# Routing's running sums as scans, GpSimd's additions held until the routing is made, and row sends at even distances

### Which function is being tuned?

```python
xn = layernorm(x)
c_q, c_kv = xn @ W_DQ + b_DQ, xn @ W_DKV + b_DKV                 # 32 wide
q = [c_q @ W_UQ + b_UQ, c_q @ W_QR + b_QR]                        # per head 128 + 32
k = [c_kv @ W_UK + b_UK, xn @ W_KR + b_KR]                        # the last part shared by the heads
attn = softmax(q @ k.T / sqrt(160)) @ (c_kv @ W_UV + b_UV)
top_w, top_idx = top_k(xn @ gate_w, 2); top_w = softmax(top_w)
y_e = gelu(xn @ w1[e] + b1[e]) @ w2[e] + b2[e]                    # e of 8, hidden width 512
out = x + attn @ W_O + b_O + sum(top_w[k] * y_of(top_idx[k]) for k in range(2))
```

### What was edited?

The counts are made in unit 3 and not in unit 8. The running sum of each expert's counts over the 32 row tiles is one scan that reads PSUM (eight scans), and the sum over the experts one scan, in place of copies and shifted additions. VectorE's routing steps are spread over units 4 to 10, and not 9 to 19. GpSimd waits for the end of the routing before unit 4's addition. The 64 sends stand at units 18 + 1.7 i, and not two in every three units from 24 on; ScalarE starts the load of a stage two units ahead and not three.

```diff
--- before.py
+++ after.py
@@ -41,7 +41,9 @@
 ADDED = 6
 STAGED = 4
 ROW = D + 2
-DISPATCH_AT = 24
+DISPATCH_AT = 18
+
+ROUTED_BY = 4
 PARTED = 4
 W2_ROW = FT * D + FT + 1
 NOWHERE = TOPK * NTOK
@@ -77,7 +79,7 @@
     b, s = u // BLOCK, u % BLOCK
     use = {1: ("query", b + 1, 3), 3: ("sums", b - 1, 0), 5: ("bias", b + 1, 0), 7: ("query", b + 2, 0),
            10: ("max", b + 1, 0), 11: ("query", b + 2, 1), 13: ("out", b - 2, 0), 15: ("query", b + 2, 2)}.get(s)
-    if u == 8:
+    if u == 3:
         use = ("counts", 0, 0)
     if u == UNITS - 1:
         use = ("out", NBLOCKS - 2, 0)
@@ -118,6 +120,9 @@
 
 FETCH_AT = {EXPERTS_AT + 2: (2, 0), EXPERTS_AT + 6: (3, 0), EXPERTS_AT + 14: (2, 1), EXPERTS_AT + 18: (3, 1),
             EXPERTS_AT + 40: (0, 0), EXPERTS_AT + 46: (1, 0), EXPERTS_AT + 56: (0, 1), EXPERTS_AT + 62: (1, 1)}
+
+
+SEND_AT = [DISPATCH_AT + i * 17 // 10 for i in range(NT * TOPK)]
 
 
 AUX_BEFORE = {use: n for n, use in enumerate(aux_uses())}
@@ -520,13 +525,14 @@
             for u in range(UNITS):
                 if u == EXPERTS_AT:
                     send_tiles()
+                if u == ROUTED_BY:
+                    pool.wait_ge(routed, 1)
                 if is_added(u):
                     add_probs(u)
                 if u >= BLOCK and u % BLOCK == 14:
                     scale_context(u // BLOCK - 1)
-                at = u - DISPATCH_AT
-                if at >= 0 and at % 3 < TOPK and at // 3 < NT:
-                    dispatch(at // 3 * TOPK + at % 3)
+                if u in SEND_AT:
+                    dispatch(SEND_AT.index(u))
                 if u in FETCH_AT:
                     fetch(*FETCH_AT[u])
 
@@ -658,9 +664,8 @@
                     bias_out(use[1])
                 if use and use[0] == "sums":
                     sums_out(use[1])
-                at = u + 3 - DISPATCH_AT
-                if at >= 0 and at % 3 == 0 and at // 3 < NT:
-                    load_stage(at // 3)
+                if u + 2 in SEND_AT[::TOPK]:
+                    load_stage(SEND_AT.index(u + 2) // TOPK)
                 if u < 0:
                     beside(u + LEAD)
 
@@ -799,7 +804,7 @@
             def over_e(v):
                 return v.unsqueeze(2).to_broadcast([P, NT, E])
             one_hot = [rt(0), rt(1)]
-            work, rest, both, pre, tot_a, tot_b = (rt(i) for i in range(2, 8))
+            work, rest, both, pre, _, up_to = (rt(i) for i in range(2, 8))
             small = rt(8, 3 * NT)
             best = [small[:, 0:NT], small[:, NT:2 * NT]]
             pick = small[:, 2 * NT:3 * NT]
@@ -818,10 +823,6 @@
                 link(dve.tensor_tensor(te(work), te(work), fall, ALU.mult))
                 link(dve.reduce_max(pick, te(work), AX.X))
                 link(dve.tensor_tensor(te(one_hot[k]), fall, over_e(pick), ALU.is_equal))
-
-            def running_sum(src, dst, step, n):
-                link(dve.tensor_copy(dst[:, 0:step], src[:, 0:step]))
-                link(dve.tensor_tensor(dst[:, step:n], src[:, step:n], src[:, 0:n - step], ALU.add))
 
             def slots(k):
                 link(dve.tensor_tensor(work, one_hot[k], pre, ALU.mult))
@@ -852,8 +853,13 @@
                 if step == 4:
 
                     dve.wait_ge(counted, 1)
-                    link(dve.tensor_copy(pre, aux[:, 0:TE]))
-                    dve.tensor_copy(tot_a, aux[:, TE:2 * TE]).then_inc(aux_read, 1)
+                    before, in_tile = aux[:, 0:TE], te(aux[:, TE:2 * TE])
+                    for e in range(E):
+                        last = dve.tensor_tensor_scan(te(up_to)[:, :, e], C["ones"][:, 0:NT], in_tile[:, :, e], 0.0,
+                                                      ALU.mult, ALU.add)
+                    link(last)
+                    link(dve.tensor_tensor(pre, before, up_to, ALU.add))
+                    dve.tensor_tensor(pre, pre, aux[:, TE:2 * TE], ALU.subtract).then_inc(aux_read, 1)
                     dve.wait_ge(aux_read, AUX_BEFORE["counts", 0, 0] + 1)
                 if step == 5:
                     dve.wait_ge(gap_exp, 1)
@@ -861,28 +867,13 @@
                     link(dve.reciprocal(first_w[:, 0, :], best[0]))
                     link(dve.tensor_tensor(first_w[:, 1, :], first_w[:, 1, :], first_w[:, 0, :], ALU.mult))
                 if step == 6:
-
-                    link(dve.tensor_tensor(pre, pre, tot_a, ALU.subtract))
-                    running_sum(tot_a, tot_b, E, TE)
-                if step == 7:
-                    running_sum(tot_b, tot_a, 2 * E, TE)
-                    running_sum(tot_a, tot_b, 4 * E, TE)
-                if step == 8:
-                    running_sum(tot_b, tot_a, 8 * E, TE)
-                    running_sum(tot_a, tot_b, 16 * E, TE)
-                if step == 9:
-                    link(dve.tensor_tensor(pre, pre, tot_b, ALU.add))
-
-                    link(dve.tensor_scalar(cum[0], tot_b[:, TE - E:TE], float(SLOTS - 1), None, ALU.add))
+                    link(dve.tensor_scalar(cum[0], up_to[:, TE - E:TE], float(SLOTS - 1), None, ALU.add))
                     link(dve.tensor_copy(tiles_i, cum[0]))
                     link(dve.tensor_scalar(tiles_i, tiles_i, SLOTS.bit_length() - 1, None, ALU.arith_shift_right))
-                if step == 10:
-                    link(dve.tensor_copy(cum[0], tiles_i))
-                    link(dve.tensor_copy(tiles, cum[0]))
-                    running_sum(cum[0], cum[1], 1, E)
-                    running_sum(cum[1], cum[0], 2, E)
-                    running_sum(cum[0], cum[1], 4, E)
-                if step == 11:
+                if step == 7:
+                    link(dve.tensor_copy(tiles, tiles_i))
+                    link(dve.tensor_tensor_scan(cum[1], C["ones"][:, 0:E], tiles, 0.0, ALU.mult, ALU.add))
+                if step == 8:
 
                     cmp_ = rt(6, NTILES * E)\
                         .rearrange("p (t e) -> p t e", e=E)
@@ -890,14 +881,14 @@
                                            cum[1].unsqueeze(1).to_broadcast([P, NTILES, E]), ALU.is_ge))
                     link(dve.reduce_sum(work[:, 0:NTILES], cmp_, AX.X))
                     link(dve.tensor_scalar(expert_of[:, :], work[:, 0:NTILES], float(E - 1), None, ALU.min))
-                if step == 12:
+                if step == 9:
                     first_slot = rest[:, 0:E]
                     link(dve.tensor_tensor(first_slot, cum[1], tiles, ALU.subtract))
                     link(dve.tensor_scalar(first_slot, first_slot, float(SLOTS), None, ALU.mult))
                     link(dve.tensor_tensor(te(pre), te(pre), first_slot.unsqueeze(1).to_broadcast([P, NT, E]), ALU.add))
-                if step == 13:
+                if step == 10:
                     link(slots(0))
-                if step == 14:
+                if step == 11:
                     slots(1).then_inc(routed, 1)
 
             def slots_transposed(i):
@@ -1008,8 +999,8 @@
                     beside(u + LEAD)
                 if 0 <= u < 3:
                     route(u + 1)
-                if 9 <= u < 20:
-                    route(u - 5)
+                for step in {4: (4,), 6: (6, 7), 7: (8,), 8: (5, 9), 9: (10,), 10: (11,)}.get(u, ()):
+                    route(step)
 
             dve.wait_ge(lowest_set, 1)
             dve.wait_ge(rstd_ready, 2)
```

### What does the profiler show before the change?

The page is one execution under the profiler, slowest core; times in us unless marked ns, Lnnn a source line. Parts: engine busy times, 40 slices in busy tenths (PEclk is TensorE's granted clock), DMA queues, the critical chain, the costliest instruction groups (busy, mean ns, idle before and its releaser), DMA issues.

```text
span 823.0 us, 12741 instructions
## 1 busy us (share of the span) xinstructions
PE 778.3 (95%) x4284; PEld 514.1 (62%) x4284; DVE 559.7 (68%) x1131; ACT 407.2 (49%) x606; POOL 587.4 (71%) x362
## 2 busy tenths in 40 slices
PE   6877889999999998989999999999999999999996
PEld 5544544656556565655899989966666665656543
DVE  5889879767666575757678888767667676766303
ACT  3452424655555554645444444454555555654661
POOL 2470552989999999996355555569879898897980
PEclk9896889999999999999999999999999999999998
DMA  9930000111111111113577777621301111000120
GB/s 252 200 91 2 2 0 2 48 44 47 43 52 56 40 50 37 54 31 89 157 214 224 216 212 218 189 42 40 54 14 38 30 41 28 15 14 3 41 65 27
DMA packets 62968, 62.12 MB, mean 75 GB/s; under 512 B 10551, under 2 KB 47287, under 8 KB 62871
## 3 DMA queue, kind: packets, MB, share of 16 engines
q1 hardware_dynamic: 48504, 43.54, 20.6%
q0 software_dynamic: 5696, 13.58, 6.4%
q10 hardware_dynamic: 8704, 4.20, 1.8%
HBM read 41.89 MB, written 18.88 MB: 74 GB/s over the span
## 4 chain that ended last, share of the span: by engine, by line
PE 84%; DVE 8%; issue 3%; DMA 2%; ACT 2%; SPq 1%; DVEq 0%
PE ps L1213 15%; PE ps L1173 14%; PE ps L1187 14%; PE ps L1174 14%; PE ps L1264 7%; PE ps L1254 6%; PE ps L1133 5%; PE ps L1097 2%; DVE mcol L998 2%; PE ps L1140 2%; DVE mcol L994 1%; DMA w_t<-w 1%; ACT probs L643 1%; PE ps L1065 1%; PE ps L1245 1%
## 5 line engine op out<-in xcount | busy, mean ns | idle before, releaser
L998 DVE TENSOR_REDUCE mcol<-ps 128x1 f32<-128x512 f32 x468 | 301.5, 685 | 165.1 <-PE ps L1213 164.1
L643 ACT ACTIVATE probs<-ps 128x1024 f32<-128x1024 f32 x256 | 258.3, 1027 | 243.4 <-PE ps L1174 233.4
L478 POOL TENSOR_TENSOR psum<-psum,probs 128x1024 f32<-128x1024 f32 x134 | 318.6, 2437 | 3.9 <-ACT probs L643 2.9
L1173 PE MATMUL ps<-q_hh,k_lh 128*128 128x512 f32 x512 | 209.4, 409 | 0.9 <-ACT probs L643 0.8
L1174 PE MATMUL ps<-q_l,k_h 67*128 67x512 f32 x512 | 204.5, 399 | 0.0
L1213 PE MATMUL ps<-k_lh,q_hh 128*128 128x512 f32 x512 | 178.7, 428 | 16.7 <-DVE mcol L994 7.1
L1213 PEld LDWEIGHTS ps<-k_lh,q_hh 128*128 128x128 f32 x512 | 93.8, 195 | 98.2 <-issue 71.3
L478 POOL TENSOR_TENSOR psum<-probs 128x1024 f32<-128x1024 f32 x32 | 77.8, 2443 | 87.3 <-PE ps L1133 50.4
L503 POOL DMA_INDIRECT y_of_tokens<-y_out,dst_of x78 | 75.1, 963 | 81.6 <-DVE y_out L936 69.8
L1187 PE MATMUL ps<-probs,ckv 128*32 128x512 f32 x1024 | 125.6, 607 | 1.0 <-ACT probs L643 1.0
L1173 PEld LDWEIGHTS ps<-q_hh,k_lh 128*128 128x128 f32 x512 | 98.3, 192 | 43.0 <-issue 14.1
(11 more groups left out here) (149 smaller groups left out, 613.6 us busy)
## 6 DMA issues: line engine op xcount, KB each, us to landing
w_t<-w SPq DMA_DIRECT2D x39, 258.5 KB, 2.8
w_t<-w SPq DMA_DIRECT2D x39, 256.0 KB, 3.1
x_sorted<-zero_row SPq DMA_DIRECT2D x1, 5070.0 KB, 31.8
xg<-x_sorted SPq DMA_DIRECT2D x39, 130.0 KB, 2.6
stage<-x_normalised ACTq DMA_DIRECT2D x32, 128.0 KB, 2.1
acc<-y_of_tokens POOLq DMA_DIRECT2D x8, 512.0 KB, 5.8
packed_w<-reciprocals SPq DMA_DIRECT2D x15, 256.0 KB
acc<-x SPq DMA_DIRECT2D x4, 512.0 KB, 7.0
```

Source lines behind the costliest of these rows:

```text
L478: pool.tensor_tensor(psum[:, pair, :], before, probs[:, u % PROBS, :], ALU.add).then_inc(pool_added, 1)
L643: act.activation(probs[:, u % PROBS, :], sc[u % 2], ACT.Exp, scale=SCALE).then_inc(probs_ready, 1)
L998: dve.reduce_max(into[:, c:c + 1], mx[:, c * QC:(c + 1) * QC], AX.X).then_inc(max_done, 1)
L1173: pe.matmul(sc[u % 2][:, here], k_lh[:, at:at + P], q_hh[:, q, :], start=True, stop=False)
```

### How fast was the old version?

| | before |
|---|---|
| median of three runs | 823.8 us (823.66 to 826.15) |
| the profiled execution, its own time | 824.84 us |
| its span | 823.0 us |
| mean granted TensorE clock | 0.973 |
| busy: TensorE, VectorE, ScalarE, GpSimd | 778.3, 559.7, 407.2, 587.4 us |

### What was expected?

The prediction took VectorE's routing as the limit first, then GpSimd from 139.26 to 383.05 us. Gains of 7 and about 5 us, less 1 us, made 11 us: 812.5 us, 8 times in 10 between 806 and 820.

### Did it help?

Run time went down by 0.79%.

The changed kernel takes 816.79 us (median of 16 runs, 813.57 to 821.39) against 823.97 us for the kernel before in the same rounds (16 runs, 819.37 to 826.38): a ratio of 0.9921, 95% interval 0.9905 to 0.9937, so 5 to 8 us faster. The profiled execution took 816.76 us, with a span of 815.0 us and a mean granted clock of 0.979 (0.973 before).

What follows compares the result with a forecast made beforehand.

Steps and rivals of the forecast that it cites:

- GpSimd paces the stretch: From 139.26 us to unit 119's additions ending at 383.05 us, GpSimd's additions, sends and scalings fill its 244 us.
- some 7 us can mostly go: TensorE's idle time from block 1's first additions to unit 119's: about 7 us, which can mostly go.
- the routing would end near 110 us: VectorE's routing: nine scans replace some twenty copies and additions, counts come five units earlier, so it ends near 110 us.
- VectorE would lose about 8 us of work: VectorE's routing sums: nine scans for some twenty copies and additions take about 8 us of work away.
- block 1's additions would start some 7 us earlier: GpSimd after the routing: held additions and block 0's sums by about 130 us, block 1's start some 7 us before 139.26.
- The eight held additions: GpSimd after the routing ends: eight additions, 19.3 us, to make before unit 19's exponential and block 0's sums.
- the first expert rows would still be in memory in time: End of attention: last sends at units 123 and 125, where GpSimd has no additions, so the rows should arrive in time.
- 4.6 us gained ahead of unit 119's addition: From block 1's first additions, four sends fewer stand before unit 119's addition: 4.6 us less for GpSimd.
- 7 + 5 - 1 = 11 us: Whole gain: 7 us at block 1's start, about 5 us on to unit 119, less 1 us for PSUM bank waits.
- The wait for the auxiliary bank: During the routing: waits on the auxiliary PSUM bank while scans read it, 1 us lost.
- The other side: Scans slow beside GpSimd, routing ends near 125 us, block 1's additions start 6 us later: 830 us; chance of slower 0.07.

### Why the forecast held within its range, and which of its steps did not

The main cause of the gain is that the routing now costs VectorE less time between the maxima that TensorE waits for: nine scans replace some twenty small operations, and GpSimd stands still while the routing runs, so that none of its operations is lengthened. TensorE therefore comes sooner to block 0's sums, at 130.56 us and not at 136.30, and GpSimd, which paces the units from 18 to 127 with 66 additions and 64 sends, can start on block 1 sooner: 43.2 us after its first addition of all, and 48.1 us before the change. In the changed kernel it is the last held addition that the sums wait for. The changed places of the sends add the smaller part: with them put back the kernel kept about 4.0 of 6.5 us (ratio 0.9952, and 0.9921 with them). The first experts start at 380.11 us and not at 388.02. Of these 7.9 us, 0.9 lie ahead of GpSimd's first addition, where nothing was changed, and 7.0 lie behind it; the measured medians differ by 7.2 us (816.79 us against 823.97, ratio 0.9921).

The end of the routing is not by itself what counts. In the kernel before GpSimd was done with block 0 at 117.74 us and idle for 21.5 us, waiting for TensorE's sums. And without GpSimd's hold the routing ended at 122.3 us, 19 us earlier than in the kernel before, yet block 0's sums started at 138.36 us, later than before.

**That GpSimd paces the stretch held.** With four sends put behind the last addition in the kernel before, the time between block 1's first addition and unit 119's last fell by 4.5 us, and with the sends of the changed kernel put ahead of it again the same time rose by 4.7 us. That is 1.13 and 1.18 us a send, where the forecast took 1.15. With the sends put back to their old places in the changed kernel the stretch took 243.8 us, as before the change. TensorE's idle time, of which the forecast said that some 7 us can mostly go, fell from 6.9 to 2.3 us between 140 and 371 us.

**That the routing would end near 110 us held: it ended at 111.5 us.** But the forecast gave the credit to the scans, eight scans in place of twenty-odd copies and additions, and counted the hold mostly as a cost to be made up. The runs show that it takes both. Without GpSimd's hold the kernel took 828.18 us, 3.4 us more than the kernel before on the same chip (ratio 1.0054). The hold alone is thus worth about 11 us in the changed kernel (1.0054 against 0.9921 of 824 us). With the old sums in place of the scans, and the hold kept, it took 821.87 us (ratio 0.9978), so the scans are worth 4.7 us. These do not add up to the gain, because each is measured with the other in place. No run held GpSimd in the kernel before, or moved the counts alone, so what either would be worth there is open.

**That VectorE would lose about 8 us of work came out at 8.8 us, by luck.** The forecast put it all down to the scans. With the old sums in the changed kernel VectorE was busy for 554.2 us, and for 550.9 us with the scans, so they account for 3.3 us. The other 5.5 us (559.7 us before the change) are about what four operations lengthened beside GpSimd had cost.

The mechanism of the hold was seen in a row of the kernel before, a cast of 32 columns that took 2.34 us beside a GpSimd addition, but it was sized at that one operation. Four such operations before the change cost 5.6 us above their quiet length: 0.99, 1.92, 1.31 and 2.34 us for what took 0.16, 0.19, 0.41 and 0.18 us when GpSimd was still. Without the hold, and with the counts made five units earlier, seven operations took 11.6 us above their length: 1.40, 2.28, 2.26, 2.26, 1.97, 1.12 and 1.78 us, where the changed kernel has 0.16, 0.17, 0.17, 0.17, 0.18, 0.40 and 0.18. The first four stood in one chain between maxima, and TensorE waited 7.16 us behind it. So with the routing in its new units, scans and all, nothing was gained unless GpSimd was held.

The Trainium skill, SBUF — State Buffer, section "Who interferes with whom", says that copies, casts and tensor-scalar operations of VectorE in a two-port mode contend with GpSimd for shared ports, which the first to issue holds for its whole instruction, that VectorE operations with two SBUF inputs contend with a GpSimd instruction that reads SBUF, and that an operation with at most one SBUF input outside those modes and a reduction do not. The traces agree: three operations in a row took 2.28, 2.26 and 2.26 us, each about the length of one GpSimd addition (9.31 us for four), the maxima (reductions out of PSUM, 1.29 us for two) took the same time with GpSimd busy and idle, and so did the eight scans (one input in PSUM, 0.99 us).

**That block 1's additions would start some 7 us earlier was too much:** it was 5.75 us, or 4.8 us counted from GpSimd's first addition. The eight held additions took 18.88 us (19.3 in the forecast), from 111.58 us, but block 0's sums stood behind them, at 130.56 us, and GpSimd then waited 3.05 us for the sums before it could start on block 1. TensorE idled 2.4 us from 120 to 140 us, and 0.7 us before the change. Most of that, 1.77 us, stands right ahead of the sums, which begin 0.1 us after the last held addition ends: this is what the hold costs.

**That the first expert rows would still be in memory in time was the step that failed, and the largest reason why the gain was 7 us and not 11.** The forecast saw that the last sends stand at units 123 and 125, and reasoned that GpSimd has no additions there. It did not follow the last send on: GpSimd reached the last four sends at 371.45 us, they took until 376.2 us, and the load of the rows was issued at 377.94 us. TensorE, done with attention at 377.45 us, stood idle for 2.66 us. The forecast counted the four sends as 4.6 us gained ahead of unit 119's addition, and they were: the stretch from block 1's first addition to it took 237.8 us and not 243.8. But from it to the first experts it now takes 8.8 us, where it took 5.0, so 3.9 us were given back. In the kernel before, sends at even distances with the last four behind that addition were worth nothing that can be told (824.5 us against 824.81, ratio 0.9992).

Nor was the wait a flaw of where the sends end. With all sends ahead of the last addition the wait fell to 0.42 us, the stretch ahead of that addition grew by 4.7 us, and the kernel took 818.79 us (ratio 0.9936, interval 0.9909 to 0.9963, which holds 0.9921). What the changed sends give on top of the routing, 2.6 us by the ratios (0.9952 with the sends put back), is 3.4 us on the traces, in three small terms. The stretch from block 1's first addition is 1.3 us shorter when sends start at unit 18 and still end by 118. Another 1.3 us comes when the last four follow unit 119's addition (4.7 us less ahead of its end, 3.4 us more behind it). The remaining 1.0 us lies ahead of block 1's first addition, where the run with the sends put back had a clock of 0.91; that may be chance, since no send stands there. The intervals of the two ratios overlap (0.9905 to 0.9937 and 0.9934 to 0.997), so the size of this share is not settled.

**The sum:** forecast 7 + 5 - 1 = 11 us. Measured on the traces, from GpSimd's first addition to the first experts: 4.84 us at block 1's start, 6.02 us on to unit 119, less 3.86 us behind it, 7.0 us in all. The result lies within the forecast's range, but the gain is a third smaller than forecast. The wait for the auxiliary bank, for which the forecast took 1 us, cannot be seen: the scans and the two operations behind them read it for 1.9 us, up to 96.9 us, and TensorE's timeline has no gap between 91 and 107 us.

The other side, a routing that ends near 125 us and a kernel slower than before, did not happen, but it is what comes without the hold: the routing then ended at 122.3 us, block 1's first addition started 51.9 us after GpSimd's first addition (48.1 before the change), and the kernel was slower than before. It was operations between the maxima that were slow beside GpSimd, and not the scans, as that rival had it.

### What carries over to other kernels?

When a chain of short vector operations shares the chip with long GpSimd operations, price each link that turns out longer beside one at the length of a GpSimd operation and not at its own, and ask which of the two can wait: here standing GpSimd still for 16.5 us was worth 11 us. When an engine is full over a stretch, moving its work behind a deadline only helps if the next consumer does not need that work; follow the last moved operation to its reader. And an engine can pace a stretch with no share in the chain of waits; compare its idle time with its work over the stretch.

### What did the runs show of the hardware that was not expected?

- A VectorE operation on 128x8 values took 2.28 us beside GpSimd additions and 0.17 us without. GpSimd lost nothing by it (9.31 us for four additions, 18.88 us for eight with VectorE free of such operations). With GpSimd working without a break each of three such operations in a row took about one addition. Size mattered little: in the kernel before one on 128x32 values took 1.92 us and one on 128x256 values 1.31 us.
- Eight scans of 32 strided values out of PSUM took 0.99 us together, 0.12 us each, less than an operation on eight columns that waits for the one before it (0.17 us and 0.04 us to the next).
- TensorE's granted clock cost a part of what was lost before the change. From 100 to 120 us it was 0.84, between its levels of 1.2 and 2.4 GHz, with gaps of 1.75 and 2.59 us in that window, and a group of 16 matmuls there took 3.36 us. In the changed kernel it was 1.00 and the groups took 1.92 us. Without the hold, with a gap of 7.16 us, it was 0.79. The gap alone does not decide: ahead of block 0's sums TensorE stood still for 1.77 us in the changed kernel and the clock stayed at 1.00, and for 1.73 us with the sends put back, where it was 0.91 from 120 to 140 us.
